# Scores and values as 64-row products, weight loads issued by ScalarE, scaling in pieces, and new instruction orders in a six-layer local-attention kernel

## The chip, the cores and the metric

The kernel runs on 8 cores of one Trainium2 chip, four on each of two dies. Every core works alone, on three of the four tiles of one of the four sequences, and there is no exchange between cores. The metric is the device time in microseconds of the slowest core, from the launch of one execution to its end.

## What is computed

The input is x of shape (4, 512, 128). First an adaptive layer norm and an attention with random features, with 16 heads of 8. Then a second adaptive layer norm and a block of six layers (DEPTH = 6). This block takes nearly all of the time:

```python
for i in range(DEPTH):
    x = attn_layer(shift_tokens(x), Wqkv[i], q_scale[i], k_scale[i], Wo[i]) + x
    x = ffn_layer(shift_tokens(x), ln_g[i], ln_b[i], W1[i], b1[i], W2[i], b2[i]) + x

def attn_layer(x, Wqkv, qs, ksc, Wo):
    q, k, v = split heads of x @ Wqkv          # 16 heads of 64
    q, k = l2norm(q) * qs, l2norm(k) * ksc     # then rotary with a scale
    ...
    # windows of 32 tokens: each looks at itself and at the window before
    sim = einsum('bhwie,bhwje->bhwij', bq, bk2) * 8.0      # 32 x 64 per head and window
    attn = softmax(where(mask, -max, sim))
    out = einsum('bhwij,bhwje->bhwie', attn, bv2)
    return out @ Wo

def ffn_layer(x, g, bln, W1, b1, W2, b2):
    a, gate = split(layernorm(x) * g + bln) @ W1 + b1      # 2 x 341 columns
    return a * gelu(gate) @ W2 + b2
```

All of it is in float32; the result is x plus a gate times the block's output.

## The kernel before

**Tiles and units.** A core owns three tiles of 128 tokens (OWN = 3). One tile in one layer is a unit, number m = 3 * layer + tile, 18 in all. A first stage (`attention1_block`) makes the input of the layers; `layers_block` does the 18 units.

**Orders.** What each engine does is cut into steps (`qk`, `v`, `rope`, `scores`, `probs`, `values`, `out_w`, `f_shift`, `f_turn`, `gate`, `value`, `down` and so on). The table TURN lists, for each engine by itself, the steps of one turn in the order in which the engine takes them, each as (kind, lag, part). In turn n the step works on unit n - lag. `order_of` writes the table out, 21 turns for TensorE. So the order of the work is fixed by hand or by a search beforehand, and the engines meet only in semaphores: each engine is a queue in which a waiting instruction holds back all behind it.

**The way of a unit.** x_turn transposes x; TensorE makes q and k (four `qk` banks of 512 columns) and v (two `v` banks). DVE multiplies q and k with the rotary tables (`rotate`, into u), ACT squares them, DVE sums the squares (`norm`), ACT and DVE make the inverse root (`root`, `newton`), POOL adds the two rotary parts (`rope_add`, into ts) and scales by the root (`scale`). TensorE transposes ts (`rope`), ACT copies the banks to SBUF. Then come scores, the softmax on DVE (`max`, `shift`, `sum`), ACT (`exp`) and POOL (`over`), the transposition of the probabilities (`probs`), the products with the values (`values`), the output projection (`out_w`, which DVE adds to x), and the feed-forward part: `f_shift`, `f_stats`, `f_root`, `f_apply`, `f_turn`, `gate`, `value`, `down`. `down` makes the x that x_turn of the unit three later takes.

**Banks.** Two rings of four PSUM banks are used in the order of TensorE's steps: `hold` for qk and scores, `tr` for all else. A step that takes a bank first waits until the step four places earlier in its ring has been read.

**Values.** The value products need v with two windows of keys on 64 partitions for every window of queries. So ACT copies the two v banks to vb (step `v`, L843), and SP's step `move_v` (L727 to L739) moves vb to vp inside SBUF, each window of keys to two places: for each half p of the heads eight DMAs of 32 partitions x 512, seven for the last tile of a layer. It waits for half 0 first, then for half 1. TensorE's `values` waits for all moves of its tile and of the tile before:

```python
pe.wait_ge(v_moved[t], 16 * MOVES[t] * (l + 1))
if t > 0:
    pe.wait_ge(v_moved[t - 1], 16 * MOVES[t - 1] * (l + 1))
```

**Block-diagonal operands.** Each score product contracts 128 rows: two heads' 64 dimensions, with q laid out in qBD so that each head's queries meet zeros in the other head's rows; the two heads' 32 queries make 64 output rows. In the same way pBD holds the probabilities of two heads with zeros between them. ACT writes these layouts with two copies of 64 partitions per bank (L857, L876, L877), and the zeros are set once in the first stage.

**Loads.** SP also issues the loads of the next layers' weights: `load_small` (rows, wo, ffn) and `load_w` (Wqkv, 1.5 MB), between the moves. POOL makes the rotary tables of the next layer from rows (`tables`).

Of the kernel before, what the change touches and what calls it, by code (L numbers as in the profile page):

```python
# [21 lines left out]
ALU = mybir.AluOpType  # L22
# [3 lines left out]
P = 128  # L26
# [3 lines left out]
OWN = 3  # L30
# [4 lines left out]
DEPTH = 6  # L35
# [112 lines left out]
def attention1_block(nc, a, big, sems):  # L148
# [6 lines left out]
    with ExitStack() as ctx:  # L155
# [70 lines left out]
        def _(pool):  # L226
# [4 lines left out]
            nc.gpsimd.memset(big["qBD"][:], 0.0)  # L231
# [5 lines left out]
            nc.gpsimd.memset(big["pBD"][:], 0.0)  # L237
# [374 lines left out]
def rope_tables(nc, pool, big, sems, l):  # L612
# [3 lines left out]
    for i in range(4):  # L616
# [8 lines left out]
        ("values", 3, 1), ("values", 3, 0), ("rope", 2, 1), ("rope", 2, 0), ("out_w", 3, 0), ("rope", 2, 3),  # L625
        ("f_shift", 3, 0), ("rope", 2, 2), ("qk", 1, 2), ("scores", 2, 1), ("f_turn", 3, 0), ("gate", 3, 0),
        ("value", 3, 0), ("scores", 2, 0), ("down", 3, 0), ("v", 1, 0), ("x_turn", 0, 0), ("v", 1, 1),
        ("qk", 0, 0), ("probs", 2, 1), ("qk", 0, 3), ("probs", 2, 0), ("qk", 0, 1),
    ],
    "scalar": [  # L630
        ("qk", 0, 0), ("probs", 2, 1), ("probs", 2, 0), ("qk", 0, 3), ("values", 2, 1), ("qk", 0, 1),
        ("values", 2, 0), ("rope", 1, 1), ("rope", 1, 0), ("rope", 1, 3), ("rope", 1, 2), ("qk", 0, 2),
        ("f_turn", 2, 0), ("gate", 2, 0), ("exp", 1, 1), ("exp", 1, 0), ("x_turn", -1, 0), ("v", 0, 0),
        ("v", 0, 1), ("root", 0, 0),
    ],
    "vector": [
        ("newton", 1, 0), ("rotate", 0, 0), ("rotate", 0, 3), ("rotate", 0, 1), ("norm", 0, 0),
        ("out_w", 2, 0), ("f_stats", 2, 0), ("f_apply", 2, 0), ("rotate", 0, 2), ("max", 1, 1),
        ("norm", 0, 1), ("shift", 1, 1), ("value", 2, 0), ("max", 1, 0), ("shift", 1, 0), ("down", 2, 0),
        ("sum", 1, 1), ("floor", 0, 0), ("sum", 1, 0),  # L640
    ],
    "gpsimd": [
        ("over", 2, 1), ("over", 2, 0), ("scale", 1, 0), ("scale", 1, 1), ("rope_add", 0, 0), ("x1b", 2, 0),
        ("f_root", 2, 0), ("rope_add", 0, 1), ("tables", 0, 0),
    ],
    "sync": [
        ("load_w", 2, 0), ("load_small", 0, 0), ("move_v", 0, 0),
# [13 lines left out]


def layers_block(nc, a, big, sems, out):
    consts, identb, mask = big["consts"], big["identb"], big["mask"]
    ident = consts[:, C_ID:C_ID + P]
    w, xT, kT, qBD, vp, pBD = (big[n] for n in ("w", "xT", "kT", "qBD", "vp", "pBD"))
    wo, ffn, rows, tab, half = (big[n] for n in ("wo", "ffn", "rows", "tab", "minus_half"))
    xr, x1s, modr = (big[n] for n in ("xr", "x1s", "modr"))
    with ExitStack() as ctx:
# [9 lines left out]
        def psum(name):  # L679
# [7 lines left out]
        pr, den = sb("pr", [P, 2, HALF]), sb("den", [P, 2, 8])  # L687
        oT = sb("oT", [P, 2, HP, P])
# [7 lines left out]
                    ("qk", "scores"), PE_ORDER)  # L696
# [3 lines left out]
                  PE_ORDER)  # L700
# [3 lines left out]
        floored, ln_done, rooted, newton_a, newton_b, rs_ready = (sig(n) for n in (  # L704
            "floored", "ln_done", "rooted", "newton_a", "newton_b", "rs_ready"))
        added, scaled = sig("rope_added", 2), sig("rope_scaled", 2)
# [17 lines left out]
        def _(sp):  # L724
            def step(kind, m, i):
# [14 lines left out]
                elif kind == "load_small" and t == OWN - 1 and l + 1 < DEPTH:  # L740

                    x_made(sp, l * OWN - 1)
                    load_small(sp, a, big, sems, l + 1)
                elif kind == "load_w" and t == OWN - 1 and l + 2 < DEPTH:

                    for c in range(4):
                        hold.filled(sp, "qk", m, c)
                    for c in range(2):
                        tr.filled(sp, "v", m, c)
                    load_qkv(sp, a, big, sems, l + 2)  # L750
# [9 lines left out]
        def _(pool):  # L760
            def step(kind, m, i):
# [43 lines left out]
        def _(act):  # L805
# [8 lines left out]
            def step(kind, m, i):  # L814
# [15 lines left out]
                elif kind == "root":  # L830

                    use(EXP_SET)
                    floored.wait(act, m)
                    nc.scalar.activation(ln[:], sf[:], ACT.Ln, scale=ROOT_GAIN * ROOT_GAIN).then_inc(ln_done[0], 1)
                    ln_done.wait(act, m)
                    rs_ready.wait(act, m - 1)
                    nc.scalar.activation(r0[:], ln[:], ACT.Exp, scale=-0.5).then_inc(rooted[0], 1)
# [7 lines left out]
                elif kind == "rope":  # L845
# [7 lines left out]
                    if j == 0:  # L853

                        src = bank.rearrange("p (k w q) -> p k w q", k=4, q=WIN)
                        for c in range(2):
                            ins = nc.scalar.activation(qBD[64 * c:64 * c + 64, m % 2, 4 * hh:4 * hh + 4, :, c, :],  # L857
                                                       src[64 * c:64 * c + 64], ACT.Copy)
                        ins.then_inc(tr.read(kind, m, i), 1)
                    else:  # L860
                        nc.scalar.activation(kT[:, 4 * hh:4 * hh + 4, WIN + t * P:WIN + (t + 1) * P],
                                             bank.rearrange("p (k c) -> p k c", c=P), ACT.Copy)\
                            .then_inc(tr.read(kind, m, i), 1)
# [4 lines left out]
                elif kind == "probs":  # L868
                    tr.filled(act, kind, m, i)
                    if m >= 1:  # L870
                        tr.filled(act, "values", m - 1, i)
# [6 lines left out]
                    ins.then_inc(tr.read(kind, m, i), 1)  # L878
                elif kind == "values":
                    tr.filled(act, kind, m, i)  # L880
                    if m >= 2:
                        tr.filled(act, "out_w", m - 2, 0)
                    nc.scalar.activation(oT[:, m % 2, :, 2 * WIN * i:2 * WIN * (i + 1)],  # L883
                                         tr.bank(kind, m, i)[:].rearrange("p (k x) -> p k x", x=2 * WIN), ACT.Copy)\
# [7 lines left out]
                elif kind == "gate":  # L892

                    use(GELU_SET)
                    tr.filled(act, kind, m, i)
                    if m >= 1:
                        tr.emptied(act, "value", m - 1, 0)
                    for k, (f0, fn) in enumerate(FT):
                        ins = nc.scalar.activation(gl[0:fn, k], tr.bank(kind, m, i)[0:fn, k * P:(k + 1) * P], ACT.Gelu,
                                                   bias=ffn[0:fn, l % 2, F_COL + 3 + k:F_COL + 4 + k])  # L900
                    ins.then_inc(tr.read(kind, m, i), 1)

# [4 lines left out]
        def _(dve):  # L907
            def step(kind, m, i):
# [6 lines left out]
                elif kind == "floor":  # L915
                    norm_done.wait(dve, m, 0)
                    norm_done.wait(dve, m, 1)
                    rooted.wait(dve, m - 1)
                    nc.vector.tensor_scalar(sf[:], ss[:], NORM_FLOOR2, None, ALU.max).then_inc(floored[0], 1)
                elif kind == "newton":  # L920

                    rooted.wait(dve, m)
                    nc.vector.scalar_tensor_tensor(nt[:], sf[:], -0.5 * ROOT_GAIN * ROOT_GAIN, r0[:], ALU.mult, ALU.mult)\
                        .then_inc(newton_a[0], 1)
                    newton_a.wait(dve, m)
# [322 lines left out]
```

## Time and profile before

| | |
|---|---|
| time before | 445.39 us, median of 3 runs (442.35 to 457.33) |
| the profiled execution | 443.41 us; span of the slowest core 441.5 us, so 1.9 us lie outside the span |
| spans of the 8 cores | 436.9 to 441.5 us |
| mean granted TensorE clock of the cores | 0.944 to 0.960 of full speed |
| PE, DVE, ACT, POOL busy | 86%, 71%, 71%, 54% of the span |
| DMA | 38.37 MB, 87 GB/s on the mean |

The trace is that of core 1. PE is TensorE, PEld its weight loads, DVE is VectorE, ACT is ScalarE, POOL is GpSimd, SP is SyncE, whose instructions only issue DMAs and so are not counted as busy. A float32 matmul leaves two records, a transposition one. Busy shares are means over the whole span; what sets the length of a turn has to be read from the waits and the timeline.

### The profile page before, as it was taken

To read this page: it belongs to the slowest core of one execution; us is meant where nothing else is said; L and a number is where in the kernel's file an instruction comes from. 1 tells how busy PE (TensorE), PEld (TensorE's weight loads), DVE (VectorE), ACT (ScalarE), POOL (GpSimd) and SP (SyncE) were. 2 spreads that over 40 slices of the span, in tenths; PEclk is the share of its full clock that TensorE was granted. 3 is DMA by queue.
4 is the path that set the end of the run, shared out by engine and by line. 5 is a ranking of instruction groups with operands and counts; after the bars stand their busy time and mean duration, and the time that the engine had idled before them with its cause. 6 is when DMAs were issued, how large, how long until landed. Compare 5 with 4: busy or idle time off the path is not lost. (4 is left out here: it accounts for less than half of the span.)

```text
span 441.5 us, 10776 instructions; the slowest of 8 cores (436.9 to 441.5 us)
## 1 busy us (share of the span) xinstructions
PE 378.5 (86%) x3846; PEld 261.9 (59%) x3846; DVE 313.8 (71%) x693; ACT 311.8 (71%) x574; POOL 236.3 (54%) x187
## 2 busy tenths in 40 slices
PE   1694968589999998999999999999999999998764
PEld 1242433347676675767757677575767657676663
DVE  3188557676787878778787787878778787784512
ACT  1355214447989788797987989788897978986632
POOL 6103402755856577655766656675655846665020
PEclk9996867789999999999999999999999999998967
DMA  8910000313512535216342153630445303122000
GB/s 218 341 50 2 0 0 6 90 25 82 151 43 64 178 96 147 55 44 197 79 146 73 38 159 108 152 85 23 125 148 153 86 10 96 35 64 70 24 7 6
DMA packets 18053, 38.37 MB, mean 87 GB/s; under 512 B 4944, under 2 KB 6352, under 8 KB 17232
## 3 DMA queue, kind: packets, MB, share of 16 engines
q1 hardware_dynamic: 18000, 37.67, 30.7%
q8 instruction: 32, 0.52, 0.5%
q14 instruction: 21, 0.17, 0.1%
HBM read 19.37 MB, written 0.20 MB: 44 GB/s over the span
## 5 line engine op out<-in xcount | busy, mean ns | idle before, releaser
L770 POOL TENSOR_TENSOR ts<-u 128x1024 f32<-128x1024 f32 x36 | 84.9, 2360 | 65.9 <-DVE u L940 65.5
L1039 PE MATMUL pH<-w,xT 128*128 128x512 f32 x144 | 77.7, 629 | 2.6 <-ACT xT L821 2.6
L775 POOL TENSOR_TENSOR ts<-ts,rs 128x1024 f32<-128x1024 f32 x36 | 67.7, 1902 | 10.5 <-DVE rs L930 10.5
L937 DVE TENSOR_TENSOR u<-pH,tab 128x512 f32<-128x512 f32 x72 | 49.6, 689 | 29.3 <-ACT sq L828 28.8
L781 POOL TENSOR_TENSOR pr<-pr,den 128x512 f32<-128x512 f32 x36 | 36.8, 1042 | 48.8 <-DVE den L965 48.8
L828 ACT ACTIVATE sq<-pH 128x512 f32<-128x512 f32 x72 | 42.5, 593 | 9.8 <-PE pH L1039 9.4
L940 DVE TENSOR_TENSOR u<-pH,tab 128x512 f32<-128x512 f32 x72 | 48.9, 680 | 0.0
L1048 PE MATMUL pT<-consts,ts 128*128 128x128 f32 x288 | 42.9, 285 | 5.1 <-POOL ts L775 5.1
L811 ACT ACT_TABLE_LOAD x35 | 44.9, 1283 | 0.6
L1085 PEld LDWEIGHTS pT<-pBD,vp 128*64 128x64 f32 x1152 | 37.3, 145 | 13.1 <-ACT pBD L877 9.4
L857 ACT ACTIVATE qBD<-pT 64x512 f32<-64x512 f32 x72 | 42.7, 592 | 3.3 <-PE pT L1048 2.4
L913 DVE TENSOR_REDUCE ss<-sq 128x16 f32<-128x1024 f32 x36 | 43.5, 1208 | 0.0
L1060 PEld LDWEIGHTS pH<-kT,qBD 128*64 128x64 f32 x1152 | 36.5, 138 | 10.5 <-issue 10.5
L1060 PE MATMUL pH<-kT,qBD 128*64 128x64 f32 x1152 | 41.5, 225 | 0.0
L1085 PE MATMUL pT<-pBD,vp 128*64 128x64 f32 x1152 | 39.8, 231 | 0.3 <-ACT pBD L877 0.3
L1120 PE MATMUL pT<-xnT,ffn 128*128 128x128 f32 (+1 forms) x216 | 30.0, 291 | 9.9 <-ACT xnT L889 9.9
L1048 PEld LDWEIGHTS pT<-consts,ts 128*128 128x128 f32 x288 | 33.8, 149 | 7.3 <-POOL ts L775 6.2
L1039 PE MATMUL pT<-w,xT 128*128 128x512 f32 x72 | 35.9, 595 | 0.0
L1096 PE MATMUL pT<-wo,oT 128*128 128x128 f32 x288 | 35.2, 275 | 0.7 <-ACT oT L883 0.7
L1070 PEld LDWEIGHTS pT<-consts,pr 128*128 128x128 f32 x144 | 17.7, 149 | 28.3 <-POOL pr L781 23.7
L1096 PEld LDWEIGHTS pT<-wo,oT 128*128 128x128 f32 x288 | 33.6, 192 | 0.8 <-ACT oT L883 0.8
L1120 PEld LDWEIGHTS pT<-xnT,ffn 128*128 128x128 f32 (+1 forms) x216 | 25.9, 186 | 13.3 <-ACT xnT L889 13.3
(162 smaller groups left out, 645.0 us busy)
## 6 DMA issues: line engine op xcount, KB each, us to landing
vp<-vb SPq DMA_DIRECT2D x276, 64.0 KB, 2.0
w<-in_Wqkv SPq DMA_DIRECT2D x6, 1536.0 KB, 7.4
ffn<-in_ffn SPq DMA_DIRECT2D x6, 537.0 KB, 7.6
wo<-in_Wo SPq DMA_DIRECT2D x6, 512.0 KB, 6.4
rows<-in_rows SPq DMA_DIRECT2D x6, 192.0 KB, 5.8
consts<-in_consts SPq DMA_DIRECT2D x1, 648.0 KB, 10.9
att<-in_att SPq DMA_DIRECT2D x1, 577.5 KB, 6.9
att<-in_att SPq DMA_DIRECT2D x1, 576.0 KB, 8.3
```

The lines of the kernel that those rows point to most:

```text
L770: nc.gpsimd.tensor_tensor(ts[:, i], u1[:, i], u2[:, i], ALU.add).then_inc(added[i], 1)
L775: nc.gpsimd.tensor_tensor(part, part, bcast(rs[:, i * H:(i + 1) * H], DH), ALU.mult)\
L811: nc.scalar.preload_act_table_set(name)
L913: nc.vector.tensor_reduce(ss[:, i * H:(i + 1) * H], sq[:, i].rearrange("p (h d) -> p h d", d=DH), AX.X, ALU.add).then_inc(norm_done[i], 1)
L937: nc.vector.tensor_tensor(u1[:, j, cols].rearrange("p (h d) -> p h d", d=DH), bank[:].rearrange("p (h d) -> p h d", d=DH), over_heads(tab[ ...
L940: nc.vector.tensor_tensor(u2[:, j, cols].rearrange("p (h s d) -> p h s d", s=2, d=DH // 2), halves_swapped(bank[:]), tab[:, l % 2, 2 * j + ...
L1039: nc.tensor.matmul(ring.bank(kind, m, i)[:], xT[:, l % 2, t * P:(t + 1) * P], w[:, l % 2, c * HALF:(c + 1) * HALF], start=True, stop=True) ...
L1048: last = nc.tensor.transpose(tr.bank(kind, m, i)[:, k * P:(k + 1) * P], ts[:, j, g], ident)
L1060: last = nc.tensor.matmul(hold.bank(kind, m, i)[64 * (w2 % 2):64 * (w2 % 2) + 64, 64 * g:64 * (g + 1)], qBD[:, m % 2, g, w2].rearrange("p ...
L1085: last = nc.tensor.matmul(block_out[64 * c:64 * c + 64, w2], vp[:, t * WPT + 2 * i + w2, (2 * j + c) * DH:(2 * j + c + 1) * DH], pBD[:, i, ...
L1096: last = nc.tensor.matmul(tr.bank(kind, m, i)[:, 0:D], oT[:, m % 2, k], wo[:, l % 2, k], start=(k == 0), stop=(k == HP - 1))
L1120: last = nc.tensor.matmul(tr.bank(kind, m, i)[0:fn, k * P:(k + 1) * P], ffn[:, l % 2, first + f0:first + f0 + fn], xnT[:], start=True, sto ...
```

## The change

**Array groups.** qBD and pBD are gone, with the memsets that set their zeros. q is copied to qT and the probabilities to pT, one copy of 128 partitions per bank. Each score product now contracts the 64 rows of one head, from partition 0 or 64, and gives 32 output rows, in one of four column groups of the array, with one head's bank and the other's written in turn; both banks are now made in one step. The value products contract 64 rows (the 64 keys that one window looks at) and give 64 x 32. There are 64 of each per unit, where there were 32 of each. The order of the heads in the weights is changed to fit.

**Scaling.** `scale` has four parts of 512 columns instead of two of 1024, and `rope` waits for its own part. `floor`, `root` and `newton` are done for q and k apart.

**Loads.** `load_small` and `load_w` are steps of ACT instead of SP.

**Orders.** TURN is new for all five engines; `move_v` itself is unchanged.

```diff
     "sync": [
-        ("load_w", 2, 0), ("load_small", 0, 0), ("move_v", 0, 0),
+        ("move_v", 0, 0),
     ],
...
                 elif kind == "scale":
-                    rs_ready.wait(pool, m)
-                    added.wait(pool, m, i)
-                    part = ts[:, i].rearrange("p (h d) -> p h d", d=DH)
-                    nc.gpsimd.tensor_tensor(part, part, bcast(rs[:, i * H:(i + 1) * H], DH), ALU.mult)\
+                    j, hh = divmod(i, 2)
+                    rs_ready.wait(pool, m, j)
+                    added.wait(pool, m, j)
+                    part = ts[:, j, hh * HALF:(hh + 1) * HALF].rearrange("p (h d) -> p h d", d=DH)
+                    nc.gpsimd.tensor_tensor(part, part, bcast(rs[:, i * 8:(i + 1) * 8], DH), ALU.mult)\
                         .then_inc(scaled[i], 1)
...
-                    src = tr.bank(kind, m, i)[:].rearrange("p (k c q) -> p k c q", c=2, q=WIN)
-                    dst = pBD[:, i].rearrange("p (k c) h q -> p k (c h) q", c=2)
-                    nc.scalar.activation(dst[0:64, :, 0::3], src[0:64], ACT.Copy)
-                    ins = nc.scalar.activation(dst[64:P, :, 1:3], src[64:P, :, ::-1], ACT.Copy)
-                    ins.then_inc(tr.read(kind, m, i), 1)
+                        tr.filled(act, "values", m - 1, 1)
+                    nc.scalar.activation(pT[:, i].rearrange("p j c -> p (j c)"), tr.bank(kind, m, i)[:], ACT.Copy)\
+                        .then_inc(tr.read(kind, m, i), 1)
...
+                elif kind == "load_small":
+
+                    if t == OWN - 1 and l + 1 < DEPTH:
+                        x_made(act, l * OWN - 1)
+
+                        for name in ("ld_rows", "ld_wo", "ld_ffn"):
+                            act.wait_ge(sems[name], 16 * (l + 1))
+                        load_small(act, a, big, sems, l + 1)
...
                     for g in range(HP):
-                        for w2 in (2 * i, 2 * i + 1):
+                        if g % 4 == 0:
+                            tr.emptied(pe, "rope", m, g // 4)
+                            tr.emptied(pe, "rope", m, 2 + g // 4)
+                        for w2 in range(WPT):
                             k0 = t * P + w2 * WIN
-                            last = nc.tensor.matmul(hold.bank(kind, m, i)[64 * (w2 % 2):64 * (w2 % 2) + 64,
-                                                                          64 * g:64 * (g + 1)],
-                                                    qBD[:, m % 2, g, w2].rearrange("p c q -> p (c q)"),
-                                                    kT[:, g, k0:k0 + 2 * WIN], start=False, stop=True,
-                                                    skip_group_check=True)
-                    last.then_inc(hold.full, 1)
+                            for c in range(2):
+                                own = slice(64 * c, 64 * c + 64)
+                                last = nc.tensor.matmul(hold.bank(kind, m, c)[WIN * w2:WIN * (w2 + 1), 64 * g:64 * (g + 1)],
+                                                        qT[own, m % 2, g, WIN * w2:WIN * (w2 + 1)],
+                                                        kT[own, g, k0:k0 + 2 * WIN], start=False, stop=True,
+                                                        skip_group_check=True)
+                                if g == HP - 1 and w2 == WPT - 1:
+                                    last.then_inc(hold.full, 1)
...
                     for j in range(H // 4):
-                        block_out = tr.bank(kind, m, i)[:, j * P:(j + 1) * P].rearrange("p (c w q) -> p w c q", c=2, w=2)
-                        for w2 in range(2):
+                        for w2 in range(WPT):
                             for c in range(2):
-                                last = nc.tensor.matmul(block_out[64 * c:64 * c + 64, w2],
-                                                        vp[:, t * WPT + 2 * i + w2, (2 * j + c) * DH:(2 * j + c + 1) * DH],
-                                                        pBD[:, i, 4 * j + 2 * w2 + c].rearrange("p c q -> p (c q)"),
-                                                        start=True, stop=True)
-                    last.then_inc(tr.full, 1)
+                                for p in range(2):
+                                    own, q0 = slice(64 * p, 64 * p + 64), WIN * w2
+                                    last = nc.tensor.matmul(tr.bank(kind, m, p)[64 * c:64 * c + 64, j * P + q0:j * P + q0 + WIN],
+                                                            vp[own, t * WPT + w2, (2 * j + c) * DH:(2 * j + c + 1) * DH],
+                                                            pT[own, c, j, q0:q0 + WIN], start=True, stop=True)
```

**TensorE, a turn in the middle.** First the kernel before, from `down` to the value products. The rows are down(n-3), v(n-1), x_turn(n), v(n-1), qk(n), the first probs(n-2), qk(n), the second probs(n-2), qk(n), and then, as the first steps of the next turn, both halves of values(n-2), two rope steps and out_w(n-2).

```order
L1127 MATMUL pT<-ffn,uT 128x128 x3
L1039 MATMUL pT<-w,xT 128x512
L1032 MATMUL pT<-consts,xr 128x128
L1039 MATMUL pT<-w,xT 128x512
L1039 MATMUL pH<-w,xT 128x512
L1070 MATMUL pT<-consts,pr 128x128 x4
L1039 MATMUL pH<-w,xT 128x512
L1070 MATMUL pT<-consts,pr 128x128 x4
L1039 MATMUL pH<-w,xT 128x512
L1085 MATMUL pT<-pBD,vp 64x2x32 x32
L1048 MATMUL pT<-consts,ts 128x128 x8
L1096 MATMUL pT<-wo,oT 128x128 x8
```

The kernel after, first from the masks and scores of unit n-2 on: f_turn(n-3), then the first half of v of unit n-2, qk(n-1), gate(n-3).

```order
L1053 MATMUL pH<-mask,identb 128x512 x2
L1063 MATMUL pH<-kT,qT 32x64 x64
L1118 MATMUL pT<-consts,xn 128x128
L1038 MATMUL pT<-w,xT 128x512
L1038 MATMUL pH<-w,xT 128x512
L1125 MATMUL pT<-xnT,ffn 128x128 x2
```

And further on in the same turn: the other half of v, of unit n-1, probs(n-2), down(n-3), rope(n-1), x_turn(n), values(n-2), rope(n-1), two qk(n), out_w(n-2), rope.

```order
L1038 MATMUL pT<-w,xT 128x512
L1073 MATMUL pT<-consts,pr 128x128 x8
L1132 MATMUL pT<-ffn,uT 128x128 x3
L1047 MATMUL pT<-consts,ts 128x128 x4
L1031 MATMUL pT<-consts,xr 128x128
L1090 MATMUL pT<-pT,vp 64x32 x64
L1047 MATMUL pT<-consts,ts 128x128 x4
L1038 MATMUL pH<-w,xT 128x512 x2
L1101 MATMUL pT<-wo,oT 128x128 x8
L1047 MATMUL pT<-consts,ts 128x128 x8
```

What moved: before, both halves of v are made in the turn after the unit's x_turn, and its value products stand two turns later. Now half 0 of v is made in the turn of the value products.

**VectorE, between the norms and the softmax.** Before: a rotation, the norm of unit n, then out_w (L969), the statistics, and the application at once after them.

```order
L940 TENSOR_TENSOR u<-pH,tab 128x512
L913 TENSOR_REDUCE ss<-sq 128x16
L969 TENSOR_TENSOR x1w<-xr,pT 128x128
L974 BN_STATS stats<-x1w 128x6
L976 BN_STATS stats<-pT 128x6
L978 BN_AGGR mv<-stats 128x2
L981 TENSOR_SCALAR ve<-mv 128x1
L986 TENSOR_SCALAR xn<-x1w,mv,frs 128x64
L987 TENSOR_SCALAR xn<-pT,mv,frs 128x64
```

After:

```order
L939 TENSOR_TENSOR u<-pH,tab 128x512
L911 TENSOR_REDUCE ss<-sq 128x16
L968 TENSOR_TENSOR x1w<-xr,pT 128x128
L973 BN_STATS stats<-x1w 128x6
L975 BN_STATS stats<-pT 128x6
L977 BN_AGGR mv<-stats 128x2
L980 TENSOR_SCALAR ve<-mv 128x1
L936 TENSOR_TENSOR u<-pH,tab 128x512
L939 TENSOR_TENSOR u<-pH,tab 128x512
L985 TENSOR_SCALAR xn<-x1w,mv,frs 128x64
L986 TENSOR_SCALAR xn<-pT,mv,frs 128x64
```

A rotation of unit n now stands between the statistics and the application. The norm ahead of out_w was there before too, but it is now that of k, whose two qk products stand behind the value products on TensorE.

**The small loads.** Before they stand on SP's queue, behind a unit's moves and ahead of the next one's:

```order
L737 DMA vp<-vb 32x512
L739 DMA vp<-vb 32x512
L607 DMA rows<-in_rows 128x384
L608 DMA wo<-in_Wo 128x1024
L609 DMA ffn<-in_ffn 128x1074
L737 DMA vp<-vb 32x512
```

After, on ACT, between the copies of the probabilities and a rope copy:

```order
L859 ACTIVATE pT<-pT 128x512 x2
L605 DMA rows<-in_rows 128x384
L606 DMA wo<-in_Wo 128x1024
L607 DMA ffn<-in_ffn 128x1074
L849 ACTIVATE kT<-pT 128x4x128
```

They no longer wait for the moves in front of them; they wait for `down` and for the loads before.

## Rows read from the trace of the kernel before

**Rows 1.** Page: busy time and share of each engine; one group, its mean ns.

```profile
PE 378.5 (86%) x3846; PEld 261.9 (59%) x3846; DVE 313.8 (71%) x693; ACT 311.8 (71%) x574; POOL 236.3 (54%) x187
...
L857 ACT ACTIVATE qBD<-pT 64x512 f32<-64x512 f32 x72 | 42.7, 592 | 3.3 <-PE pT L1048 2.4
```

**Rows 2.** Waits of PE from 110 to 400 us: total, times, longest.

```profile
PE pT L1120 <- ACT xnT L889: 8.8, 16, 0.6
PE pT L1127 <- DVE uT L995: 4.1, 16, 0.3
```

**Rows 3.** Timeline of PE, first and last value products: start, duration.

```profile
100.67 1.50 PE L1085 MATMUL pT<-pBD,vp 128*64 128x64 f32 x44
...
423.83 3.27 PE L1085 MATMUL pT<-pBD,vp 128*64 128x64 f32 x64 [0.28 <-ACT pBD L877]
```

**Rows 4.** Timeline of PE from 200 to 224 us: scores, v, qk, values, rope.

```profile
206.56 1.15 PE L1060 MATMUL pH<-kT,qBD 128*64 128x64 f32 x32
...
209.71 1.02 PE L1039 MATMUL pT<-w,xT 128*128 128x512 f32 x2
210.57 1.07 PE L1039 MATMUL pH<-w,xT 128*128 128x512 f32 x2
...
214.19 2.09 PE L1085 MATMUL pT<-pBD,vp 128*64 128x64 f32 x64
216.20 1.09 PE L1048 MATMUL pT<-consts,ts 128*128 128x128 f32 x8
```

**Rows 5.** Timeline of SP's queue; last, landing of all L739 moves.

```profile
211.12 0.51 SPq L737 DMA_DIRECT2D vp<-vb  x1
...
220.98 0.58 SPq L739 DMA_DIRECT2D vp<-vb  x1
221.60 0.56 SPq L607 DMA_DIRECT2D rows<-in_rows  x1
...
229.74 0.51 SPq L737 DMA_DIRECT2D vp<-vb  x1
...
238.45 0.58 SPq L737 DMA_DIRECT2D vp<-vb  x1
...
DMA to landing us min/median/max: 2.0/2.0/4.6
```

**Rows 6.** Timeline of PE, first stage, products in row and column groups.

```profile
28.13 1.13 PE L516 MATMUL pK<-att,kT 64*128 64x512 f32 x4
29.10 2.28 PE L524 MATMUL pQ<-att,qT 64*128 64x512 f32 x4
...
56.79 1.81 PE L574 MATMUL pU<-phiT,nxt 128*32 128x384 f32 x16 [0.44 <-DVE nxt L434]
```

**Rows 7.** Timeline of ACT and DVE: apply, vb copy, rotate, norm, out_w, statistics.

```profile
202.63 0.31 DVE L986 TENSOR_SCALAR xn<-x1w,mv,frs 128x64 f32<-128x64 f32 x1 [0.66 <-POOL frs L784]
...
210.50 1.08 ACT L843 ACTIVATE vb<-pT 128x512 f32<-128x512 f32 x2
...
216.61 0.68 DVE L937 TENSOR_TENSOR u<-pH,tab 128x512 f32<-128x512 f32 x1
...
217.80 1.21 DVE L913 TENSOR_REDUCE ss<-sq 128x16 f32<-128x1024 f32 x1
...
219.12 0.29 DVE L969 TENSOR_TENSOR x1w<-xr,pT 128x128 f32<-128x128 f32 x1
...
219.94 0.23 DVE L976 BATCH_NORM_STATS2 stats<-pT 128x6 f32<-128x64 f32 x1 [0.27 <-PE pT L1104]
...
220.44 0.15 DVE L981 TENSOR_SCALAR ve<-mv 128x1 f32<-128x1 f32 x1
```

**Rows 8.** PE after an idle; then windows, last the granted clock, DMA.

```profile
83.04 3.83 PE L1048 MATMUL pT<-consts,ts 128*128 128x128 f32 x16 [5.06 <-POOL ts L775]
...
81.70:88.50 6.80, 5.46 (x19) 3.77 (x19) 4.02 (x6) 3.54 (x7) 5.50 (x3) 0.50 0.31 77
...
83.10:86.30 3.20, 2.79 (x13) 2.40 (x12) 1.98 (x3) 2.99 (x6) 3.20 (x2) 0.50 0.43 103
```

More of the change, by code:

```diff
@@ L624 @@
     "tensor": [
[L625 to L628, printed above, removed]
+        ("rope", 2, 1), ("f_shift", 3, 0), ("scores", 2, 0), ("f_turn", 3, 0), ("v", 2, 0), ("qk", 1, 0),
@@ L629 @@
+        ("gate", 3, 0), ("value", 3, 0), ("qk", 1, 1), ("v", 1, 1), ("probs", 2, 1), ("probs", 2, 0),
+        ("down", 3, 0), ("rope", 1, 2), ("x_turn", 0, 0), ("values", 2, 0), ("rope", 1, 3), ("qk", 0, 3),
+        ("qk", 0, 2), ("out_w", 2, 0), ("rope", 1, 0),
     ],
     "scalar": [
-        ("qk", 0, 0), ("probs", 2, 1), ("probs", 2, 0), ("qk", 0, 3), ("values", 2, 1), ("qk", 0, 1),
-        ("values", 2, 0), ("rope", 1, 1), ("rope", 1, 0), ("rope", 1, 3), ("rope", 1, 2), ("qk", 0, 2),
-        ("f_turn", 2, 0), ("gate", 2, 0), ("exp", 1, 1), ("exp", 1, 0), ("x_turn", -1, 0), ("v", 0, 0),
@@ L634 @@
-        ("v", 0, 1), ("root", 0, 0),
+        ("f_turn", 3, 0), ("v", 2, 0), ("exp", 2, 1), ("exp", 2, 0), ("gate", 3, 0), ("qk", 1, 0),
+        ("qk", 1, 1), ("v", 1, 1), ("probs", 2, 1), ("probs", 2, 0), ("load_small", 0, 0), ("rope", 1, 2),
+        ("x_turn", 0, 0), ("root", 1, 0), ("values", 2, 0), ("values", 2, 1), ("qk", 0, 3), ("load_w", 3, 0),
+        ("rope", 1, 3), ("qk", 0, 2), ("rope", 1, 0), ("rope", 1, 1), ("root", 0, 1),
     ],
     "vector": [
-        ("newton", 1, 0), ("rotate", 0, 0), ("rotate", 0, 3), ("rotate", 0, 1), ("norm", 0, 0),
@@ L638 @@
-        ("out_w", 2, 0), ("f_stats", 2, 0), ("f_apply", 2, 0), ("rotate", 0, 2), ("max", 1, 1),
-        ("norm", 0, 1), ("shift", 1, 1), ("value", 2, 0), ("max", 1, 0), ("shift", 1, 0), ("down", 2, 0),
-        ("sum", 1, 1), ("floor", 0, 0), ("sum", 1, 0),
+        ("floor", 1, 0), ("newton", 1, 0), ("rotate", 0, 3), ("norm", 0, 1), ("out_w", 2, 0),
+        ("f_stats", 2, 0), ("rotate", 0, 2), ("f_apply", 2, 0), ("floor", 0, 1), ("max", 1, 1), ("max", 1, 0),
+        ("shift", 1, 1), ("shift", 1, 0), ("sum", 1, 1), ("sum", 1, 0), ("newton", 0, 1), ("value", 2, 0),
@@ L641 @@
+        ("rotate", 0, 0), ("down", 2, 0), ("rotate", 0, 1), ("norm", 0, 0),
     ],
     "gpsimd": [
-        ("over", 2, 1), ("over", 2, 0), ("scale", 1, 0), ("scale", 1, 1), ("rope_add", 0, 0), ("x1b", 2, 0),
-        ("f_root", 2, 0), ("rope_add", 0, 1), ("tables", 0, 0),
+        ("f_root", 2, 0), ("rope_add", 0, 1), ("over", 1, 1), ("over", 1, 0), ("scale", 0, 2),
+        ("scale", 0, 3), ("rope_add", 0, 0), ("scale", 0, 0), ("scale", 0, 1), ("tables", -1, 0),
+        ("x1b", 1, 0),
     ],
@@ L660 @@
 PE_ORDER = order_of("tensor")
+BANK_ORDER = [(kind, m, j) for kind, m, i in PE_ORDER for j in ((0, 1) if kind in ("scores", "values") else (i,))]
 def layers_block(nc, a, big, sems, out):
@@ L852, in step @@
                     bank = tr.bank(kind, m, i)[:]
[L853 to L858, printed above, removed]
-                        ins.then_inc(tr.read(kind, m, i), 1)
[L860 to L863, printed above, removed]
+                    dst = (qT[:, m % 2, 4 * hh:4 * hh + 4] if j == 0 else
+                           kT[:, 4 * hh:4 * hh + 4, WIN + t * P:WIN + (t + 1) * P])
+                    nc.scalar.activation(dst, bank.rearrange("p (k c) -> p k c", c=P), ACT.Copy)\
+                        .then_inc(tr.read(kind, m, i), 1)
                 elif kind == "exp":
@@ L1043, in step @@
                     j, hh = divmod(i, 2)
-                    scaled.wait(pe, m, j)
+                    scaled.wait(pe, m, i)
                     tr.free(pe, kind, m, i)
@@ L1073, in step @@
                 elif kind == "values":
-                    tr.emptied(pe, "probs", m, i)
+                    for c in range(2):
+                        tr.emptied(pe, "probs", m, c)
                     pe.wait_ge(v_moved[t], 16 * MOVES[t] * (l + 1))
@@ L1203 @@
     four = 4 * np.arange(H // 4)
-    v_heads = [j + 2 * half + (half ^ c) for half in range(2) for j in four for c in range(2)]
-    o_heads = [j + 2 * (p ^ c) + p for j in four for p in range(2) for c in range(2)]
+    v_heads = [j + 2 * p + c for p in range(2) for j in four for c in range(2)]
+    o_heads = v_heads
     wv = w["Wqkv"][:, :, 2 * INNER:].reshape(DEPTH, D, H, DH)[:, :, v_heads]
```

91 lines of the change are left out of this document (45 added, 46 removed).

## Prediction

> **What bounds the kernel now.** I read the page's busy table first: PE is busy 86% of the span, DVE and ACT 71% [rows 1]. The reader should take from it that TensorE is the first candidate, not that it is the bound, since a share is a mean over stages. So next the waits of PE in the steady stretch, 110 to 400 us: for ACT's xnT 8.8 us, for DVE's uT 4.1, 13 us in 290 [rows 2]. PE idles some 5% there, so a turn of the pipeline costs what its instructions cost in a row. The turn's length comes from the starts of the value products: first 100.67, last 423.83, 17 steps of 19.0 us [rows 3]. [rows 4] are pieces of one such turn of PE. DVE and ACT have slack, so shortening only their work pays nothing.
>
> One row on SyncE decides more than all this. `move_v` copies the values of a unit from vb into vp with 16 DMAs (14 for the last tile of a layer), one after the other on SP's queue. For one unit the first starts at 211.12, the last at 220.98, and the median from issue to landing is 2.0 us [rows 5]: 11.9 us from the first issue to the last landing. The 14 of the next unit go from 229.74 to 238.45, so 10.7 us. In the kernel before nobody sees this: v of unit m is made in turn m+1 and its value products stand in turn m+3.
>
> **The change, part by part.** Names: in PE's turn n let c be unit n-2, b be n-1, a be n, d be n-3.
>
> *Array groups.* Scores were 16 matmuls per half, 32 records in 1.15 us; now 64 matmuls per unit, half the rows and half the output columns each. Values were 32 matmuls, 64 records from 214.19 to the next product at 216.20, 2.01 us; now 64, 128 records [rows 4]. Does the array run groups side by side? Two row groups: four records of 64x512 are issued in 0.97 us (28.13 to 29.10), where two of 128x512 take 0.86 (209.71 to 210.57). Four column groups: 16 records of 128*32, 384 wide, take 1.81 us [rows 6]; at the wide product's rate of 0.43 us for 512 they would be 16 x 0.32 = 5.2 us one by one. Both kinds overlap, so I take values, four tiles at a time, at the 2.0 us they had (twice the records, twice the tiles) and scores, eight tiles, at half, 0.95 us a unit less. The bounds: scores 0.95 us less, or one matmul at a time as if the new tiles did not add up. Then each matmul takes what a pair of records takes now, 1.15/16 = 0.07 us: 64 x 0.07 = 4.5 us, against 2.3 for scores and 2.0 for values.
>
> *A rule that speaks against the small products.* The rows show 32 records in 1.15 us, 36 ns each, and 64 in 2.01, 31 ns each [rows 4]: nothing here issues faster for long, though 16 records of [rows 6] overlap four by four. The Trainium skill, page "TensorE: Matmul & The Clock Gate", section "Wait — 56ns, not 53.3ns?", says that the start-to-start time never drops below about 25 ns however few columns a matmul has. By that rule 128 records would take 3.2 us, so values would grow by 1.2 us. My own sum keeps 2.0 us.
>
> *ScalarE's copies.* q's rope copies and the probability copies were two of 64 partitions per bank, 0.59 us each [rows 1]; now one of 128. That is four fewer per unit, 2.4 us less of ACT, against one more small ln and exp. DVE gets three more small newton operations and a floor. Neither engine sets the turn, so both are worth nothing by themselves. The two memsets that go stand at POOL's start, ahead of nothing that waits: 0.
>
> *Scaling in pieces.* A scale of 1024 columns becomes two of 512, and halves release each rope product alone. It shortens the way into the first scores only, and there v now stands behind the scores.
>
> *New orders: v.* This is the term that counts. PE's order now has v's first half of unit c right after f_turn(d), and values(c) 12 rows further on in the same turn, while SP still waits for exactly that half first, and only then issues all 16 DMAs. From F, the start of f_turn, to F again, with the durations of [rows 4, 5, 7]:
> - f_turn 0.1, v 1.0, ACT's copy 0.6, hops 0.1: SP starts at F+1.8
> - 11.9 us of moves: values(c) may start at F+13.7
> - values 2.0, rope(b,3) 0.45, qk(a,3) 1.0: F+17.2
> - ACT's square 0.6, DVE rotate 1.2, then norm(a,1) 1.2, which now stands ahead of out_w: F+20.2
> - out_w 0.3, f_shift to its statistics 0.5, the statistics 0.65, rotate(a,2), now between statistics and apply, 1.2, apply 0.6: F+23.4, with hops 23.7.
>
> Two units in three have 16 moves, one has 14 and takes 22.5: mean 23.3 against 19.0. The rest of the turn is not late: from F, PE's work ahead of values (v, qk, gate, value, qk, v, probs, down, rope, x_turn) is 7.0 us, its waits for softmax, ACT and DVE bring it to F+8 at most (down waits for the gelu copy behind exp and a table load; x_turn for DVE's down). So some 5.7 us of every turn PE stands still for v_moved. Scores(b) end near F+22.8, so half the scores' gain and more is slack.
>
> *The clock.* After a PE idle of 5.06 us the granted clock stood at 0.50 for the stretch 81.70 to 88.50, on core 0 after one of 4.47 us at 0.50 from 83.10 to 86.30; 16 transposes then took 3.83 us where 8 take 1.09, that is 16 in some 1.9 [rows 4, 8]. An idle of 5.7 us in every turn should do the same each time, and what comes next is on the path. Half of 3.4 us, 1.7 a turn, is my value; the ends are 0 and half of core 1's 5.5 us of work at this level, 2.75.
>
> *Weight loads from ScalarE.* They leave SP, where one takes some 0.56 us to issue [rows 5], and ACT issues them after probs(c). ACT has that time while PE waits, and w, after qk(a,3), costs at most 0.56 us in each of four turns, 0 to 2 us in all. Queued behind them on ACT are rope(b,2) and x_turn. But `load_small` now starts about F+8.5, amid the moves, where it used to start after them. Moves took up to 4.6 us to land, 2.6 more than the median [rows 5]: I take 2.0 us in five units, 10; bounds 0 and 13. tables stand ahead of x1b(c) on POOL; the rows land some 6 us before out_w is there, so they are made in time: 0.
>
> **The sum**, against the profiled execution, 443.4 us:
> - first values 3 us later (v follows the scores, then 11.9 us)
> - 16 steps: 23.3 + 1.7 - 19.0 = 6.0 each, 96
> - the last step has no unit a, so neither norm nor rotates and 2.7 us less: 3
> - small loads 10
>
> 443.4 + 112 = 555; the median of the runs shown is 2 us above the profiled one: 557 us. The tail behind the last values does not change.
>
> **The rivals.** *The clock stays up*, since late ropes or copies split the idle: 17 x 1.7 = 29 less, 528 us. For it: all of the long stretch from 110 to 400 shows PE at work, so no row tells of an idle inside a turn; against it: [rows 8], on two cores. Without the loads' 10 us as well, 518. *The tiles do not add up or issue is the floor:* values 1.2 to 2.5 us longer, scores by 2.2 instead of 1 shorter, past their slack of 0.9: 2.6 to 3.8 us a turn, 600 to 620 us. For it: no row has eight tiles; against it: [rows 6]. *Nothing is done side by side* is its upper end, the case in which the change does not do what it says. *The other side, faster:* the moves hide after all. Then the turn is PE's own work, 19.0 less 0.95 for the scores and less most of its 0.9 us of waits: some 17.3, 17 x 1.7 = 29 less, 414 us. It decides at F+8: 16 moves would have to land in 6.2 us after v, one every 0.28 us instead of 0.6. In [rows 5] none does.
>
> **How the numbers follow.** Forecast 0.53 (540 to 575), clock stays up 0.23 (512 to 535), tiles 0.17, moves hidden 0.03, moves some 4.5 us shorter than in [rows 5], so that a turn stays near 19 us, 0.04. The range leaves out the last two and the upper half of the tile case: 510 to 605. About 2% is what a measurement of this kernel can tell from no change: faster 0.03, same 0.04, slower 0.93.
>
> **What would show it.** In the changed profile: the value products' matmul idle 4 to 6 us ahead of each unit, ended by a DMA vp<-vb or seen as a wait; starts of values 24 to 26 us apart; SP issuing without pause for half of each turn, right behind ACT's vb; granted clock 0.5 in a piece of each turn; the value group 2.0 us (or over 3, the tile rival); PE's busy share near 65%. I am wrong if PE does not wait for vp, or if the steps are below 21 us.

## The result and the profile after

The changed kernel takes 619.0 us (median of 4 runs, 616.87 to 621.62), the kernel before 445.58 us beside it: ratio 1.397, 95% interval 1.384 to 1.411. It is slower, as forecast, but 62 us above the forecast of 557 and outside its range. In the profiled execution of the changed kernel (619.19 us) the cores of die 0 ran at a lower clock than those of die 1, 613.8 against 605.1 us, so what a change is worth is taken from the ratios, and the rows serve for order, mechanism and the shares of a turn.

The page of the changed kernel, busy time and instructions, then its waits of PE from 110 to 590 us (total, times, longest):

```profile
PE 430.7 (70%) x6150; PEld 303.0 (49%) x6150; DVE 381.8 (62%) x765; ACT 264.2 (43%) x536; POOL 237.2 (38%) x221
```

```profile
PE pT L1090 <- issue: 53.6, 8, 11.9
PE pT L1090 <- DMA vp<-vb: 40.1, 10, 4.7
PE pT L1073 <- POOL pr L774: 10.7, 28, 2.1
PE pT L1125 <- ACT xnT L871: 7.5, 13, 0.8
```

PE's share fell from 86% [rows 1] to 70%. Where the two waits of [rows 2] made 13 us, the value products (L1090) now wait 94 us. Where the row says "issue" the profile names no releaser, but the 11.94 us wait that ends at 370.81 ends 0.2 us after the last move lands. The forecast order of events is all in one turn of PE; the columns are start, duration, line, operation, tile, count and the idle ahead:

```profile
319.90 1.51 PE L1063 MATMUL pH<-kT,qT 64*32 64x64 f32 x128
322.02 0.33 PE L1118 MATMUL pT<-consts,xn 128*128 128x128 f32 x1 [0.61 <-DVE xn L986]
322.18 1.03 PE L1038 MATMUL pT<-w,xT 128*128 128x512 f32 x2
...
331.97 0.33 PE L1031 MATMUL pT<-consts,xr 128*128 128x128 f32 x1
335.62 3.64 PE L1090 MATMUL pT<-pT,vp 64*64 64x32 f32 x128 [3.32 <-DMA vp<-vb]
339.19 1.11 PE L1047 MATMUL pT<-consts,ts 128*128 128x128 f32 x4
```

f_turn at 322.02 is F. v follows it, everything else of the turn is over by F+10.3, and PE then stands still until vp is there, at F+13.6. This unit has only 14 moves. A turn with 16 moves and no loads among them, the one before it, reaches its value products at F+15.0:

```profile
294.65 0.33 PE L1118 MATMUL pT<-consts,xn 128*128 128x128 f32 x1 [0.61 <-DVE xn L986]
309.63 3.64 PE L1090 MATMUL pT<-pT,vp 64*64 64x32 f32 x128 [4.70 <-DMA vp<-vb]
```

Value products start at 104.11 first and 596.34 last: 17 steps of 28.95 us against 19.0 [rows 3]. The group takes 3.6 us and the rope behind it twice its time, because the clock has gone; PE's busy time, granted clock and DMA by stretch:

```profile
335.40:339.30 3.90, 3.68 (x129) 0.50 0.02 4
322.00:335.00 13.00, 8.31 (x40) 1.00 0.29 71
```

The difference adds up: first values 3.4 us later, 17 steps 169.1 us more, the tail 2.6 us more, together the 175.1 us between spans of 441.5 and 616.6. My sum had 109 us for the steps, so 60 us of them were not in it. Two rows show where to look first. DVE's floor, one of the smallest operations, is now the costliest group of DVE:

```profile
L917 DVE TENSOR_SCALAR sf<-ss 128x16 f32<-128x16 f32 x36 | 57.7, 1602 | 0.6
```

And in the unit whose small loads go out amid the moves, the moves of L740 from 357 to 364 us land late, against 2.0 us in [rows 5]:

```profile
DMA to landing us min/median/max: 1.9/7.6/7.7
```

### The profile page after: what moved, and what is told of

It reads as the page before. It is cut to its first block and busy times, and to the rows that moved or that the text cites. A ratio compares the mean times of both kernels' runs of the same rounds, so it can differ in the third digit from the quotient of the medians.

```text
span 616.6 us, 15498 instructions; the slowest of 8 cores (601.4 to 616.6 us)
## 1 busy us (share of the span) xinstructions
PE 430.7 (70%) x6150; PEld 303.0 (49%) x6150; DVE 381.8 (62%) x765; ACT 264.2 (43%) x536; POOL 237.2 (38%) x221
## 5 line engine op out<-in xcount | busy, mean ns | idle before, releaser
L1090 PE MATMUL pT<-pT,vp 64*64 64x32 f32 x2304 | 66.2, 290 | 107.8 <-issue 67.6
L1090 PEld LDWEIGHTS pT<-pT,vp 64*64 64x64 f32 x2304 | 63.8, 219 | 111.5 <-issue 111.5
L1038 PE MATMUL pH<-w,xT 128*128 128x512 f32 x144 | 92.7, 761 | 0.8 <-ACT xT L814 0.6
L768 POOL TENSOR_TENSOR ts<-ts,rs 128x512 f32<-128x512 f32 x72 | 73.5, 1042 | 30.6 <-DVE rs L929 30.6
L782 POOL TENSOR_TENSOR x1b<-x1w,rows 128x128 f32<-128x128 f32 x18 | 8.2, 455 | 159.0 <-DVE x1w L968 159.0
L865 ACT ACTIVATE oT<-pT 128x512 f32<-128x512 f32 x36 | 19.5, 594 | 107.3 <-PE pT L1090 107.3
L917 DVE TENSOR_SCALAR sf<-ss 128x16 f32<-128x16 f32 x36 | 57.7, 1602 | 0.6
L1047 PE MATMUL pT<-consts,ts 128*128 128x128 f32 x288 | 51.1, 320 | 5.3 <-POOL ts L768 5.3
L1038 PEld LDWEIGHTS pH<-w,xT 128*128 128x128 f32 x144 | 33.6, 258 | 29.0 <-issue 27.7
L828 ACT ACTIVATE ln<-sf 128x16 f32<-128x16 f32 x36 | 7.8, 216 | 88.4 <-DVE sf L917 88.3
```

The lines of the kernel that those rows point to most:

```text
L768: nc.gpsimd.tensor_tensor(part, part, bcast(rs[:, i * 8:(i + 1) * 8], DH), ALU.mult)\
L917: nc.vector.tensor_scalar(sf[:, heads], ss[:, heads], NORM_FLOOR2, None, ALU.max).then_inc(floored[i], 1)
L1038: nc.tensor.matmul(ring.bank(kind, m, i)[:], xT[:, l % 2, t * P:(t + 1) * P], w[:, l % 2, c * HALF:(c + 1) * HALF], start=True, stop=True) ...
L1047: last = nc.tensor.transpose(tr.bank(kind, m, i)[:, k * P:(k + 1) * P], ts[:, j, g], ident)
L1090: last = nc.tensor.matmul(tr.bank(kind, m, p)[64 * c:64 * c + 64, j * P + q0:j * P + q0 + WIN], vp[own, t * WPT + w2, (2 * j + c) * DH:(2 ...
```

## Experiments

**Half 1 of the moves first.** On SyncE:

```
-                    for p in range(2):
+                    for p in (1, 0):
```

> The changed kernel, with SyncE taking half 1 of a unit's values (made a turn earlier) ahead of half 0: 8 of the 16 move DMAs then go out a turn early, and only 8 stand between v's half 0 and the value products. Theory (the moves are the path): the values start some 4.7 us earlier in each of 17 turns (8 issues at 0.59 us), 619 - 80 = 539 us, 530 to 550. Rival (something else becomes ready just before the moves, so that they are not what sets the turn): 590 us or more, and PE's wait at the value products ended by another engine. Rival (the clock comes back as well, since PE's idle shrinks to about 1 us): under 520.

Measured: 506.35 us, ratio 1.134 (1.129 to 1.139), 113 us less than the change. The steps of the value products are 21 to 22 us in most turns and the clock of the cores 0.92 to 0.94. The waits of PE from 110 to 480 us:

```profile
PE pT L1073 <- POOL pr L774: 14.0, 34, 2.2
PE pT L1090 <- issue: 12.3, 7, 5.2
PE pT L1101 <- ACT oT L865: 9.9, 12, 2.2
```

The moves set the turn, and the clock is a second price of the same wait: the rival that adds it is the one that held. Swapping the order of two waits on one queue was worth 113 us.

**v's half 0 a turn earlier.** In PE's table, and likewise in ScalarE's:

```
-("f_turn", 3, 0), ("v", 2, 0), ("qk", 1, 0),
+("f_turn", 3, 0), ("qk", 1, 0),
-("qk", 1, 1), ("v", 1, 1), ("probs", 2, 1)
+("qk", 1, 1), ("v", 1, 1), ("v", 1, 0), ("probs", 2, 1)
```

> The changed kernel, with v's half 0 made right behind half 1 of the same unit, one turn earlier, on TensorE and ScalarE; nothing else differs. Theory: PE's waits at the value products go (103 us in 480) and most of the pieces at granted clock 0.5 with them (some 2 us a turn): 17 x 8.5 = 144 us less, 475 us, 450 to 500. Rival (the orders are as good as those before once v is early): 430 us or less. Rival (vp is only one of several late things, softmax or the feed-forward chain follow close behind): over 520.

Measured: 509.72 us, ratio 1.141 (1.134 to 1.148). That is 109 us less, not 144: outside the theory's range and short of the rival over 520. It is no better than the first run, though here all 16 moves are off the path. The largest wait of PE is now for ACT's xnT, 21.2 us. So once the moves are away something else holds the turn at 22 us, still 3 above that of before.

**Loads from SyncE.**

```
 "sync": [
-        ("move_v", 0, 0),
+        ("move_v", 0, 0), ("load_small", -2, 0), ("load_w", 1, 0),
```

> The changed kernel, with the weight loads (rows, Wo, feed-forward weights, and Wqkv) issued by SyncE again, behind the moves of a unit instead of amid them; orders and products as changed. Theory: in the five units with small loads the last move lands 2 us after its issue again instead of 5.5 to 8.1: 5 x 5 = 25 us less, 594 us. Rival (my forecast's size): 10 us less, 609. Rival (the loads only displace a wait that would be there anyway, or they delay the next moves from SyncE's own queue just as much): 615 to 630.

Measured: 600.22 us, ratio 1.346 (1.339 to 1.353): 19 us less by the medians, 23 by the ratios. The theory's 25 is met nearly, my 10 is not. The same loads, queued behind the moves, keep them at 2.0 us; issues from 349 to 364 us, median to landing last:

```profile
vp<-vb SPq DMA_DIRECT2D x16, 64.0 KB, 2.0
ffn<-in_ffn SPq DMA_DIRECT2D x1, 537.0 KB, 6.5
```

**Another form of floor.**

```
-nc.vector.tensor_scalar(sf[:, heads], ss[:, heads], NORM_FLOOR2, None, ALU.max)
+nc.vector.scalar_tensor_tensor(sf[:, heads], ss[:, heads], NORM_FLOOR2, ss[:, heads], ALU.max, ALU.max)
```

> The changed kernel, with DVE's floor written as scalar_tensor_tensor max, max instead of tensor_scalar max; same values. Theory: the tensor_scalar form cannot run beside a POOL operation and waits for its end (mean 1.6 us instead of 0.2), the other form does not: floor takes 0.1 to 0.3 us, and as it stands ahead of max, newton and ScalarE's root, 1.5 to 3 us of every turn goes: 619 - 25 to 50 = 570 to 594 us. Rival (floor's wait is for data, and the form does not matter): duration stays near 1.6 us, 619. Rival (floor gets fast, but the moves still end at the same time): 0.2 us, and 612 or more.

Measured: 614.96 us, ratio 1.378 (1.372 to 1.384), and floor still 1602 ns. The theory that this other form would be free falls. Both forms are held alike; a third was not tried. What floor's end follows is what runs beside it. DVE's floor and POOL's rope addition of that run, start and duration:

```profile
321.21 2.07 DVE L917 SCALAR_TENSOR_TENSOR sf<-ss 128x16 f32<-128x16 f32 x1
```

```profile
320.90 2.35 POOL L762 TENSOR_TENSOR ts<-u 128x1024 f32<-128x1024 f32 x1 [0.69 <-DVE u L939]
```

Floor ends at 323.28, the addition at 323.25. In 34 of its 36 instances floor ends 0.03 us after an addition; in the other two the addition starts only after floor and it takes 0.17 us.

**No floor.** The norm's sum goes to sf, and the step is gone; what floor waited for, the root of the unit before, the norm now waits for:

```
-nc.vector.tensor_reduce(ss[:, i * H:(i + 1) * H], ...
+nc.vector.tensor_reduce(sf[:, i * H:(i + 1) * H], ...
-        ("floor", 1, 0), ("newton", 1, 0), ... ("floor", 0, 1),
+        ("newton", 1, 0), ...
```

> The changed kernel without the floor: the norm's sum is written straight to sf, and the max with NORM_FLOOR2 is left out (the computation lacks that one bound; the instruction and its 1.6 us go). Theory (floor ends only when POOL's rope addition beside it ends, ScalarE's root waits for it and stands ahead of the copies of f_turn and v, so SyncE starts its moves at F+3.3 instead of F+1.8): 17 x 1.5 = 25 us less, 594 us. If the late max counts as well: 580. Rival (floor's time lies beside other waits): 612 to 619.

Measured: 596.54 us, ratio 1.337 (1.330 to 1.344): 22 us less by the medians, 27 by the ratios, as expected. Two starts of value products that follow each other:

```profile
300.46 3.64 PE L1086 MATMUL pT<-pT,vp 64*64 64x32 f32 x128 [5.25 <-DMA vp<-vb]
...
325.46 1.83 PE L1086 MATMUL pT<-pT,vp 64*64 64x32 f32 x60 [3.87 <-DMA vp<-vb]
```

25.0 us, and four more of its turns are 24.9 to 25.1: these meet the 23.3 + 1.7 of my loop. Its turns with small loads are 31 to 33 us, and others up to 27.7.

**PE kept at work during the wait.** Ahead of the wait for vp:

```
+for _ in range(6):
+    nc.tensor.matmul(tr.bank(kind, m, 0)[:], ident, consts[:, C_ROT:C_ROT + HALF], start=True, stop=True)
```

> The changed kernel, with six matmuls of 128x512 on constants ahead of TensorE's wait for vp in every unit (some 5 us, into the bank that the value products overwrite; the result is the same), so that the engine works where it stood idle. Theory (the clock is lost to the idle and costs 2 to 3 us a turn: value products at 3.6 instead of 2.0 us, the rope behind them 0.9 instead of 0.45): 17 x 2.5 = 42 us less, 577 us, 565 to 590, with no piece at 0.5 in the steady stretch. My forecast's size, 1.7 a turn: 590. Rival (the lower clock does not matter, as it falls into slack): 615 to 620. Rival (the filling overruns the wait and costs more than the clock gives back): over 625.

Measured: 594.06 us, ratio 1.332 (1.326 to 1.339): 25 us less by the medians, 29 by the ratios, with 108 matmuls more. That is 1.5 to 1.7 us a turn, near my 1.7 and not the 42 us of the theory. Most of two turns of 25.5 us, 392 to 417 us being the second:

```profile
308.00:333.00 25.00, 22.36 (x346) 1.00 0.16 39
392.00:417.00 25.00, 22.42 (x337) 1.00 0.16 39
```

In these turns the clock stays up, so it was the idle that took it. In the turns with small loads it does not: the wait outlasts the filling by 3.7 to 6.1 us and the value products run at 0.50 to 0.57 again. And the 25 us are a net. From the value products to the next f_turn PE does the same work in both kernels. First the changed kernel, then this one:

```profile
309.63:322.02 12.39, 11.78 (x295) 0.79 0.02 5
398.08:413.05 14.97, 14.38 (x294) 0.62 0.02 4
```

```profile
391.64:401.62 9.98, 9.38 (x294) 1.00 0.02 4
474.66:484.64 9.98, 9.38 (x294) 1.00 0.02 3
```

Over the 17 steps this stretch makes 224.9 us in the changed kernel and 189.4 with the filling, 35 us less. From f_turn to the value products the filling costs 10 us, as it often ends after the moves have landed.

**The products alone.** Everything of before, with the scores and values of the change:

```
-("values", 3, 1), ("values", 3, 0), ("rope", 2, 1)
+("values", 3, 0), ("rope", 2, 1)
-("qk", 1, 2), ("scores", 2, 1), ("f_turn", 3, 0), ("gate", 3, 0), ("value", 3, 0), ("scores", 2, 0), ("down", 3, 0)
+("qk", 1, 2), ("scores", 2, 0), ("f_turn", 3, 0), ("gate", 3, 0), ("value", 3, 0), ("down", 3, 0)
```

> The kernel before with only the products changed: scores and values as 64-row products in groups of the array, one step each, with the copies that go with them. Orders, loads, floor, newton and scaling are those of before; values stand where their first half stood, scores where their first half stood. Theory (PE sets the turn, scores take 0.8 to 0.95 us less a unit and values the same): 17 x 0.9 = 15 us less, 430 us, ratio 0.965. Rival (PE's order then waits for softmax or ACT instead, and the gain goes into that): 440 to 447. Rival (the scores of a unit as one step make max and exp late): over 450.

Measured: 508.16 us, ratio 1.141 (1.132 to 1.150). This is the surprise of the study: the part that I took for a small gain costs 63 us by itself, together with the joining of their halves into one step that comes with it. The products do what I forecast, scores 1.51 us a unit and values 2.0. Two other things happen. First, waits: with the second half of the scores no longer behind value, down waits for uT, 20.0 us over the stretch, and PE also waits for oT and xnT:

```profile
PE pT L1123 <- DVE uT L985: 20.0, 15, 1.6
PE pT L1092 <- ACT oT L873: 11.3, 14, 1.1
PE pT L1116 <- ACT xnT L879: 8.8, 16, 0.6
PE pH L1054 <- issue: 11.4, 5, 5.2
```

Second, PE stops inside a group of scores, and not at its half, the one place inside the group that has a wait:

```profile
359.66 1.31 PE L1054 MATMUL pH<-kT,qT 64*32 64x64 f32 x104
366.21 0.65 PE L1054 MATMUL pH<-kT,qT 64*32 64x64 f32 x24 [5.24 <-issue]
366.79 0.47 PE L1109 MATMUL pT<-consts,xn 128*128 128x128 f32 x1
367.81 2.93 PE L1116 MATMUL pT<-xnT,ffn 128*128 128x128 f32 x12 [0.55 <-ACT xnT L879]
```

From 110 to 480 us PE's timeline has 12 idles without a releaser, within groups or ahead of them, 24.5 us in all, while the kernel before has none from 110 to 400. The long one falls in the transfer of Wqkv, and the clock is gone for 9 us behind it. Stretches (us, busy of PE, PEld, DVE, ACT and POOL, granted clock, DMA share, GB/s), then PE alone behind it:

```profile
361.00:366.20 5.20, 0.00 (x0) 0.00 (x0) 0.25 (x1) 0.00 (x0) 2.34 (x1) 0.71 0.60 249
```

```profile
366.20:375.50 9.30, 7.79 (x47) 0.50 0.01 3
```

**Three parts undone at once.** v early, loads from SyncE, no floor, with the diffs above.

> The changed kernel with three parts undone at once: v's half 0 a turn earlier (as in the run with v early, 510 us), loads from SyncE, and no floor (the max with NORM_FLOOR2 is left out of the computation). Theory (with the moves off the path the loads cost nothing more; TensorE's wait of 1.6 us a turn for xnT is ScalarE's root behind the floor, and goes): 17 x 1.7 = 29 us less than 510, 480 us. Rival (the orders themselves hold the turn at 22 us): 503 to 512. Rival (DVE's 3.4 us a turn come off the turn whole): 455 us.

Measured: 464.53 us at its lowest, median 468.76 (up to 483.41, 4 runs), against 445.41 (444.03 to 447.6): 4 to 5% above before; no interval of the ratio is to be had for it. It lies between the theory's 480 and the rival's 455. The stops are there at the same places of the program as in the run with v early, though at other times. Stops of that run, then of this one:

```profile
135.84 0.35 PE L1063 MATMUL pH<-kT,qT 64*32 64x64 f32 x17 [1.19 <-issue]
173.03 1.06 PE L1090 MATMUL pT<-pT,vp 64*64 64x32 f32 x27 [2.87 <-issue]
206.59 0.45 PE L1063 MATMUL pH<-kT,qT 64*32 64x64 f32 x30 [1.59 <-issue]
```

```profile
130.06 0.35 PE L1072 MATMUL pH<-kT,qT 64*32 64x64 f32 x17 [1.19 <-issue]
162.90 0.65 PE L1099 MATMUL pT<-pT,vp 64*64 64x32 f32 x27 [3.14 <-issue]
192.21 0.45 PE L1072 MATMUL pH<-kT,qT 64*32 64x64 f32 x30 [1.59 <-issue]
```

The same 17, 27 and 30 records are left behind the stop each time, so the stop is tied to a place in the code and not to data or time. I read it as one of fetching the code. It fits that PE has 6150 records of matmuls where it had 3846 [rows 1], and that the page counts 50 packets of code on one queue in the products-alone run, against 32 before. The times of the packets speak for it more strongly. In the products-alone run there are 44 in the 370 us, and each of the 12 stops ends 2.0 to 3.1 us after one of them starts. In the three longest stops, 4.0 to 5.2 us, the packet starts only 1.7 to 3.0 us after PE has stopped, amid a transfer of 182 to 249 GB/s. The page's row, then the one packet that starts within the stop of 360.97 to 366.21, in the window 363.5 to 364:

```profile
q8 instruction: 50, 0.82, 0.7%
```

```profile
q8 instruction: 1, 0.02, 11.7%
```

No run isolates it all the same: none changes the fetching and nothing else.

The Trainium skill, page "Runtime: NRT & Kernel Launch", section "Instruction fetch mechanics", says that the engine fetches its code by itself in blocks and that crossing into a new block is mostly hidden. The kernel before agrees, with no stop; the products alone do not, with 24.5 us in 370, if the stops are what I take them for.

## Why the prediction was wrong

- *The moves are on the path, and PE waits for vp each turn.* Right as a mechanism: two runs that take them off gain 113 and 109 us. The times are late by more than one. The turn shown first has 14 moves, for which my loop gives F+12.5, and measured F+13.6; with 16 moves it gives F+13.7, and five of the seven such turns without loads measured F+14.9 to F+15.0. That 13.6 stands so near to 13.7 is an accident.
- *SP starts at F+1.8.* Wrong. In the changed kernel vb's copy starts at 324.69, F+2.7, behind root, and SP starts its first move at F+3.3. Root waits for floor, which stands on DVE behind apply, beside POOL's rope addition.
- *"DVE gets three more small newton operations and a floor ... worth nothing."* This is the first step that failed. Floor takes 1.6 us where I had none, and is worth 22 to 27 us. It sat in a row of the kernel before that I did not look at: floor beside POOL's addition at 78.51 took 1.29 us there, and elsewhere 0.17 at the median.
- *"Half of 3.4 us, 1.7 a turn, is my value"*, for the clock. The second step that failed: a mechanism right and its size too small. From the value products to the next f_turn PE's same 291 to 295 records take 13.2 us on the mean at a granted clock of 0.62 to 0.79, against 9.98 where it stays at 1.00. Stops inside the scores are 0.3 of these 3.2 us (five of them, 4.8 us in all), which leaves some 2.9 a turn for the clock. On core 5, of the other die, the stretch is 12.8 us and leaves some 2.5. Both lie far above my 1.7, about my upper bound of 2.75. That the filling gave back 1.5 to 1.7 a turn is its gain less its own cost, and no confirmation.
- *Small loads, 2.0 us in five units, 10 in all.* The third, mis-sized: the last move landed 5.5 to 8.1 us after its issue. Four of the five sets of loads fall into the steps and make F to the values 19.6 to 21.9 us, 6 more than in other turns with 16 moves, 24 in all; undone, the loads are worth 19 to 23 us. I took the longest landing of [rows 5] for what a load amid the moves costs, but there the loads came behind them.
- *The turn of 23.3 + 1.7 us.* Met without floor in the five turns of 24.9 to 25.1, but not on the mean: the others, the last one apart, are longer, by the loads or behind the values.
- *The tiles add up.* Right: 128 records of scores in 1.51 us, 12 ns each, values 2.0 us at full clock. The rule of 25 ns from the page "TensorE: Matmul & The Clock Gate", section "Wait — 56ns, not 53.3ns?", of the Trainium skill does not hold here for such tiles, and my tile rival, though its 600 to 620 us happens to hold the time, is wrong in its mechanism.
- *The products cost nothing else.* Failed. With the kernel before around them they cost 63 us alone. In the changed kernel the stops inside the scores are the 4.8 us above; how much of the rest the wait for the moves covers is not separated.
- *First values 3 us late.* The number was met, 3.4 us, and by luck. The first small loads go out at 93.66, amid the first unit's moves, and its last move, issued at 98.39, landed 5.5 us later. At 2.0 us it would have landed at 100.4, no later than the first values of before at 100.67. The 3.4 us belong to the loads.
- *The last step 3 us longer than before.* It was 5.5 us longer, 24.5 us.

The 60 us of the steps can be placed by cutting each step at f_turn. From F to the values my loop and the 10 us of loads give 236 us over 17 steps, and 267 were measured: 31 us, of which 14 are the loads' beyond my 10, and the rest, about one a turn, fits floor's delay of the first move. From the values to the next F the loop gives 197, the clock's 1.7 with them, and 225 were measured: 28 us, some 23 of them the clock and 5 the stops. This is read on the slowest core of one execution of each kernel. The gains of the runs without floor and with loads from SyncE were each measured alone and need not add. Not settled is why the clock stays low so much longer in some turns than in others (means of 0.62 and 0.79 in the rows above, between levels of 0.50 and 1.00). Nor was a version tried that keeps the orders of before and splits the scores around value, and nothing run here beats the kernel before.

## What to carry to other kernels

Before a producer is moved closer to its consumer, count what stands between them on every queue, from the first issue to the last landing, and check which of its parts the queue waits for first: one swapped order of waits was worth 113 us here. Where TensorE will stand idle in every turn, take the price of the clock from the work behind the idle, here 9.98 us that became 12 to 15. Price also what a small operation runs beside, and what a load lands among. And a product cut into twice the instructions has a price in code, which no row of the products' own durations shows: look for stops inside a group.

## What the runs showed that I had not expected

- DVE's 128x16 floor, SBUF to SBUF, does not end before the POOL addition that runs beside it: 1.35 and 2.07 us instead of 0.17, in either of two forms.
- A 64 KB move inside SBUF landed in 2.0 us, and in 7.6 us when 1.24 MB of loads from another queue were issued amid the moves.
- PE stopped for up to 5.24 us within a group of 128 records, at the same places of the code in two kernels that run at different paces, and in the products-alone run each stop ended 2.0 to 3.1 us after a packet of code had started; in the steady stretch of the kernel with 3846 records there is no such stop.
- After idles of 3 to 12 us in every turn, TensorE had a granted clock of 0.62 to 0.79 over the 12 to 15 us behind them; kept at work through the idle, it did the same work in 9.98 us at 1.00.
